# Edge units placed by layer, node lookup in five batches, and Sign matrices on ScalarE

## What was changed

Each layer has an order of its own. Layer one keeps the old one. In layers two and three only 8 plain units stand in front, and the other 50 stand between the edge units, two or three behind each. In layer one, the 40 gathers that find the edge nodes come in five batches of 8, one gather a slot, each batch just ahead of the edge units that need it (slots 5 to 12, 17 to 24, 29 to 36, 41 to 48, 53 to 60); VectorE works out each batch for itself, and the stores into the table of slots follow batch by batch (from slot 22, ending in slot 77; before, one a slot from slot 21 to 60). For the second count ScalarE makes the two matrices of a tile as signs, -1 and 1, where VectorE made them as 0 and 1; TensorE then has two products a tile in place of three, and VectorE corrects for the signs in the table.

```diff
+    def spread(lead):
+        left = len(plain_units) - lead - 1
+        order = plain_units[:lead]
+        for i, tiles in enumerate(edge_units):
+            order += [tiles, *plain_units[lead + left * i // len(edge_units):lead + left * (i + 1) // len(edge_units)]]
+        return order + plain_units[-1:]
+
+    LEADS = [18, 8, 8]
+    ORDERS = [spread(lead) for lead in LEADS]
...
+    MADE_AT = [{tiles[0]: l * UL + pos for pos, tiles in enumerate(order)} for l, order in enumerate(ORDERS)]
+    EDGE_AT = [MADE_AT[l][tiles[0]] for l in range(L) for tiles in edge_units]
...
-        NODE_SLOT = 1
-        NODES_A_SLOT = 4
-        KNOWN_SLOT = NODE_SLOT + -(-ET // NODES_A_SLOT)
-        PUT_SLOT = TABLE_SLOT + 6
-        PUTS_A_SLOT = 1
+        BATCH = 8
+        BATCHES = -(-ET // BATCH)
+        KNOWN_SLOT = [EDGE_AT[BATCH // 2 * b] - 4 for b in range(BATCHES)]
+        NODE_SLOT = [KNOWN_SLOT[t // BATCH] - BATCH - 1 + t % BATCH for t in range(ET)]
+        PUT_SLOT = [KNOWN_SLOT[t // BATCH] + BATCH + t % BATCH for t in range(ET)]
...
             def load_h(u):
-                source = u.no - UL
+                source = MADE_AT[u.l - 1][u.tiles[0]]
...
+            def count_signs(i):
+                pe.wait_ge(split_out, i + 1)
+                begin, end = i % ET == 0, i % ET == ET - 1
+                pe.matmul(signs_a, ones_short[:], tiles_above[i % HB], start=begin, stop=end)
+                pe.matmul(signs_b, places_from[i % HB], tiles_above[i % HB], start=begin, stop=end).then_inc(counted, 1)
...
+            def sign_tile(t):
+                i = ET + t
+                act.wait_ge(counted, i - HB + 1)
+                nc.scalar.activation(tiles_above[i % HB], tile_row, ACT.Sign, bias=key_hi[1][:, t:t + 1])
+                nc.scalar.activation(places_from[i % HB], place_row, ACT.Sign,
+                                     bias=key_lo[1][:, t:t + 1]).then_inc(split_out, 1)
...
+                for t in range(ET):                       # ScalarE, between center() and square(u, 0)
+                    if T == COUNT_SLOT + t // COUNTS_A_SLOT:
+                        if t == 0:
+                            act.wait_ge(keys_known, 1)
+                        sign_tile(t)
...
                 if u.edge:
-                    pool.wait_ge(nodes_known, 2)
+                    pool.wait_ge(nodes_known, 2 + u.tiles[-1] // BATCH)
...
                 for t in range(ET):                       # GpSimd
-                    if T == NODE_SLOT + t // NODES_A_SLOT:
+                    if T == NODE_SLOT[t]:
                         ...
                         pool.indirect_dma_start(node_found[:, t:t + 1], None, node_dram,
-                                                bass.IndirectOffsetOnAxis(rank_row[:, t:t + 1], 0)).then_inc(nodes_found, 16)
-                    if T == PUT_SLOT + t // PUTS_A_SLOT:
+                                                bass.IndirectOffsetOnAxis(rank_row[:, t:t + 1], 0)).then_inc(nodes_found[t // BATCH], 16)
+                    if T == PUT_SLOT[t]:
...
-            def find_edge_nodes():
-                dve.wait_ge(nodes_found, 16 * ET)
+            def find_edge_nodes(b):
+                at = slice(BATCH * b, min(BATCH * (b + 1), ET))
+                dve.wait_ge(nodes_found[b], 16 * len(range(ET)[at]))
...
+            then(nc.vector.tensor_scalar(key_hi[1][:], key_hi[1][:], -1.0, -0.5, ALU.mult, ALU.add))
+            nc.vector.tensor_scalar(key_lo[1][:], key_lo[1][:], -1.0, 0.5, ALU.mult, ALU.add).then_inc(keys_known, 1)
...
-                for i in range(ET):                       # VectorE, between normal() and add_bias(u, 0)
-                    if T == COUNT_SLOT + i // COUNTS_A_SLOT:
-                        split_tile(ET + i)
...
-                if T == KNOWN_SLOT:
-                    find_edge_nodes()
+                for b in range(BATCHES):
+                    if T == KNOWN_SLOT[b]:
+                        find_edge_nodes(b)
                 if T == TABLE_SLOT:
-                    then(nc.vector.tensor_scalar(table[:], slot_no, total[:, 0:1], None, ALU.add))
+                    then(nc.vector.tensor_scalar(table[:], slot_no, total[:, 0:1], float(-EP // 2), ALU.add, ALU.add))
                     dve.wait_ge(counted, 2 * ET)
-                    then(nc.vector.tensor_tensor(table[:], table[:], count_a, ALU.subtract))
-                    nc.vector.tensor_tensor(table[:], table[:], count_b, ALU.add).then_inc(prep, 1)
+                    for part_, scale in ((signs_a[:, 0:NT], -0.25), (signs_a[:, 1:NT + 1], -0.25),
+                                         (signs_b[:, 0:NT], 0.25), (signs_b[:, 1:NT + 1], -0.25)):
+                        then(nc.vector.scalar_tensor_tensor(table[:], part_, scale, table[:], ALU.mult, ALU.add))
```

More of the change, by code:

```diff
@@ L40, in build_program @@
     plain_units = [tuple(range(t, min(t + 2, NT))) for t in range(ET, NT, 2)]
[L41 to L47, removed]
-    UNITS = L * UL
-    AHEAD = [sum(len(t) for t in ORDER[:i]) for i in range(UL)]
+    UL = len(edge_units) + len(plain_units)
+    UNITS = L * UL
+    def spread(lead):
[6 more added lines that the diff above has]
+    ORDERS = [spread(lead) for lead in LEADS]
+    LEAD = LEADS[0]
+    AHEAD = [[sum(len(t) for t in order[:i]) for i in range(UL)] for order in ORDERS]
+    MADE_AT = [{tiles[0]: l * UL + pos for pos, tiles in enumerate(order)} for l, order in enumerate(ORDERS)]
+    EDGE_AT = [MADE_AT[l][tiles[0]] for l in range(L) for tiles in edge_units]
     class Unit:
@@ L58, in __init__ @@
             self.l, self.pos = divmod(no, UL)
-            self.tiles = ORDER[self.pos]
+            self.tiles = ORDERS[self.l][self.pos]
             self.n = len(self.tiles)
             self.edge = self.tiles[0] < ET
-            self.ahead = NT * self.l + AHEAD[self.pos]
+            self.ahead = NT * self.l + AHEAD[self.l][self.pos]
             self.upto = self.ahead + self.n
@@ L194, in build_program @@
         count_a, count_b = ps_s[0][:, 0:NT], ps_s[1][:, 0:NT]
+        signs_a, signs_b = ps_s[0][:, 0:NT + 1], ps_s[1][:, 0:NT + 1]
+        W_SLOT = {1: 3, 2: 24, 3: 32, 4: 40, 5: 48}
+        W_DIAG = (2, 4)
+        BATCH = 8
[3 more added lines that the diff above has]
+        PUT_SLOT = [KNOWN_SLOT[t // BATCH] + BATCH + t % BATCH for t in range(ET)]
+        COUNT_SLOT = 0
+        COUNTS_A_SLOT = 3
+        TABLE_SLOT = COUNT_SLOT + 1 + -(-ET // COUNTS_A_SLOT)
+        SRC_AHEAD = 6
+        assert NODE_SLOT[0] > 1 and TABLE_SLOT < LEAD - 2 and PUT_SLOT[0] > TABLE_SLOT + 3
+        assert PUT_SLOT[-1] + 2 < EDGE_AT[len(edge_units)] - SRC_AHEAD
         ident_in_sem, const_in_sem = sem("ident_in_sem"), sem("const_in_sem")
@@ L205, in build_program @@
         rowtab_stored, node_stored, slot_stored = sem("rowtab_stored"), sem("node_stored"), sem("slot_stored")
-        nodes_found, slots_put, src_found = sem("nodes_found"), sem("slots_put"), sem("src_found")
+        nodes_found = [sem(f"nodes_found{b}") for b in range(BATCHES)]
+        slots_put, src_found, keys_known = sem("slots_put"), sem("src_found"), sem("keys_known")
         nodes_known, table_turned, table_done = sem("nodes_known"), sem("table_turned"), sem("table_done")
@@ L223, in build_program @@
         o_root, o_move, o_done = sem("o_root"), sem("o_move"), sem("o_done")
-        W_SLOT = {1: 3, 2: 24, 3: 32, 4: 40, 5: 48}
-        W_DIAG = (2, 4)
-        NODE_SLOT = 1
-        NODES_A_SLOT = 4
-        KNOWN_SLOT = NODE_SLOT + -(-ET // NODES_A_SLOT)
-        COUNT_SLOT = 0
-        COUNTS_A_SLOT = 3
-        TABLE_SLOT = COUNT_SLOT + 1 + -(-ET // COUNTS_A_SLOT)
-        PUT_SLOT = TABLE_SLOT + 6
-        PUTS_A_SLOT = 1
-        SRC_AHEAD = 6
-        assert KNOWN_SLOT < LEAD - 4 and TABLE_SLOT < LEAD - 2
-        assert PUT_SLOT + -(-ET // PUTS_A_SLOT) < UL + LEAD - SRC_AHEAD
         def rows(dram, u):
@@ L340, in count_tile @@
                 above, from_ = tiles_above[i % HB], places_from[i % HB]
-                begin, end = i % ET == 0, i % ET == ET - 1
+                begin, end = i == 0, i == ET - 1
                 pe.matmul(count_a, ones_short[:], above[:, 0:NT], start=begin, stop=False)
@@ L434, in tensor_program @@
                             pe.wait_ge(table_done, 1)
-                        count_tile(ET + i)
+                        count_signs(ET + i)
                 if ahead.exists:
@@ L510, in take_sum_high @@
                 if u.eno > 0:
-                    before = Unit(u.no - (3 if u.tiles[0] > 0 else UL - 3 * (len(edge_units) - 1)))
+                    before = Unit(EDGE_AT[u.eno - 1])
                     act.wait_ge(z_ready, before.ahead + j + 1)
                 nc.scalar.copy(sT_hi[j][:], sumT[j][:]).then_inc(e_high, 1)
+            def sign_tile(t):
[4 more added lines that the diff above has]
+                                     bias=key_lo[1][:, t:t + 1]).then_inc(split_out, 1)
             def out_mean(u):
@@ L673, in gpsimd_program @@
```

(39 more changed lines are left out.)

## The program it belongs to

```python
def _sage_conv(h, src, dst, Wl, bl, Wr):
    msg = h[src]
    s = jax.ops.segment_sum(msg, dst, num_segments=N_NODES)
    cnt = jax.ops.segment_sum(jnp.ones((src.shape[0], 1), h.dtype), dst, num_segments=N_NODES)
    agg = s / jnp.maximum(cnt, 1.0)
    return agg @ Wl.T + bl + h @ Wr.T
...
    for Wl, bl, Wr, g, b in params:          # three layers
        h = residual + _sage_conv(h, src, dst, Wl, bl, Wr)
        h = _layer_norm(h, g, b)
        h = _prelu(h, a_prelu)
        residual = h
...
    x = _layernorm(x + gnn(x, edge_index, ...), axis=-1)
```

## The kernel as it stood

| what | us |
|---|---|
| median of three runs | 2182.62 (2179.12 to 2182.93) |
| profiled execution | 2179.82 |
| span of its profile | 2178.0 |
| TensorE matmul busy | 2056.2 (94%) |
| VectorE busy | 1725.8 (79%) |
| GpSimd busy | 1513.2 (69%) |
| ScalarE busy | 1186.9 (54%) |
| TensorE idle from 0 to 200 us | 50.7 |
| TensorE waiting for the compares in layer one | 32.5 |
| TensorE idle from 400 to 700 us (layer one, edge units) | 0 |
| TensorE idle from 800 to 1400 us (layer two) | 0 |
| TensorE idle from 1450 to 1600 us (layer three, plain units) | 18.4 |

### One profiled run, no edit

The page is one execution under the profiler, slowest core; times in us unless marked ns, Lnnn a source line. Parts: engine busy times, 40 slices in busy tenths (PEclk is TensorE's granted clock), DMA queues, the critical chain, the costliest instruction groups (busy, mean ns, idle before and its releaser), DMA issues.

```text
span 2178.0 us, 31040 instructions
## 1 busy us (share of the span) xinstructions
PE 2056.2 (94%) x10342; PEld 1694.7 (78%) x10342; DVE 1725.8 (79%) x2656; ACT 1186.9 (54%) x2485; POOL 1513.2 (69%) x1198
## 2 busy tenths in 40 slices
PE   6779999999999999999999999998899999999990
PEld 4557888888888888888888888876788888888880
DVE  7659798899877788777777777767888888988873
ACT  3424455445444455444444444467777777777774
POOL 2887788888876556555555555467888888888875
PEclk8889999999999999999999999999999999999995
DMA  5346666666676445444444444354555555555542
GB/s 181 131 143 217 213 222 215 220 225 208 207 213 208 170 155 177 153 145 145 145 149 151 148 151 151 117 197 170 182 200 203 193 194 198 197 195 195 201 145 80
DMA packets 180942, 387.46 MB, mean 178 GB/s; under 512 B 20107, under 2 KB 20552, under 8 KB 180782
## 3 DMA queue, kind: packets, MB, share of 16 engines
q1 hardware_dynamic: 142222, 271.80, 36.6%
q0 software_dynamic: 38560, 113.67, 15.7%
HBM read 220.81 MB, written 164.79 MB: 177 GB/s over the span
## 4 chain that ended last, share of the span: by engine, by line
PE 57%; POOL 24%; issue 15%; DVE 3%; ACT 1%; DMA 0%; POOLq 0%; SPq 0%; ACTq 0%; DVEq 0%
PE ps_z L374 47%; POOL out L655 9%; PE ps_t L355 6%; POOL y L638 3%; PE ps_s L367 3%; POOL orstd L644 3%; POOL rstd L632 3%; POOL omove L647 2%; POOL node_found L673 2%; POOL msg L626 2%; DVE y L762 1%; POOL hin L603 1%; DVE sumT L716 0%; PE ps_s L342 0%; DVE ps_z L754 0%
## 5 line engine op out<-in xcount | busy, mean ns | idle before, releaser
L374 PE MATMUL ps_z<-w_hi,hT_hi 128*128 128x512 f32 x1884 | 767.5, 407 | 1.6 <-DVE y L762 1.6
L638 POOL TENSOR_TENSOR y<-y,shift 128x1024 f32<-128x1024 f32 (+1 forms) x237 | 576.4, 2432 | 270.8 <-DVE y L762 268.8
L374 PE MATMUL ps_z<-w_lo,hT_hi 128*128 128x512 f32 x1884 | 750.3, 398 | 0.0
L374 PE MATMUL ps_z<-w_hi,hT_lo 128*128 128x512 f32 x1884 | 748.2, 397 | 0.0
L488 ACT ACTIVATE junk<-ps_z 128x512 f32<-128x512 f32 x471 | 279.7, 595 | 700.6 <-DVE ps_z L754 683.5
L767 DVE SCALAR_TENSOR_TENSOR hout<-hout,slope_less,y 128x1024 f32<-128x1024 f32 (+1 forms) x237 | 472.3, 1993 | 18.6 <-ACT hout L503 18.6
L374 PEld LDWEIGHTS ps_z<-w_hi,hT_lo 128*128 128x128 f32 x1884 | 357.0, 189 | 86.4
L374 PEld LDWEIGHTS ps_z<-w_lo,hT_hi 128*128 128x128 f32 x1884 | 358.2, 190 | 76.5
L374 PEld LDWEIGHTS ps_z<-w_hi,hT_hi 128*128 128x128 f32 x1884 | 358.9, 190 | 75.3 <-DVE y L762 2.0
L762 DVE SCALAR_TENSOR_TENSOR y<-ps_z,rstd,gain 128x512 f32<-128x512 f32 x471 | 330.1, 741 | 84.1 <-POOL rstd L632 84.1
L754 DVE TENSOR_TENSOR ps_z<-ps_z,bias_rows 128x512 f32<-128x512 f32 x314 | 215.0, 694 | 209.6 <-PE ps_z L374 209.4
(11 more groups left out here) (127 smaller groups left out, 2246.6 us busy)
## 6 DMA issues: line engine op xcount, KB each, us to landing
h_scratch<-hout SPq DMA_DIRECT2D x156, 512.0 KB, 3.0
hin<-h_scratch SPq DMA_DIRECT2D x156, 512.0 KB, 4.4
x_by_slot<-hin SPq DMA_DIRECT2D x78, 512.0 KB, 3.5
o_sb<-x_by_slot SPq DMA_DIRECT2D x78, 512.0 KB, 3.7
rowtab<-edge_row_table SPq DMA_DIRECT2D x60, 256.0 KB, 4.6
stage<-in_WrT SPq DMA_DIRECT2D x3, 1024.0 KB, 7.9
stage<-in_WlT SPq DMA_DIRECT2D x3, 1024.0 KB, 7.0
hin<-in_x,node_get POOLq DMA_INDIRECT x157, 3.6
```

What stands on the lines that cost most here:

```text
L374: mm = pe.matmul(acc, a[:, k, :], ww[:, k, :], start=start, stop=stop and k == KC - 1 and a is a_lo)
L638: nc.gpsimd.tensor_tensor(y[u.r2][:, 0:u.n, :], y[u.r2][:, 0:u.n, :], moved, ALU.add).then_inc(shifted, 1)
```

## Expected

The prediction took GpSimd to bound layer one's start and layer three's edge units, and TensorE layer two. Its terms summed as 2182.6 - 37 + 4 = 2150 us, range 2132 to 2167.

## Timing with the edit

About level: a run takes 0.43% less time than it did.

The changed kernel takes 2171.78 us (2170.0 to 2172.29), against 2180.89 for the kernel before in the same rounds: a ratio of 0.9957, with a 95% interval of 0.9946 to 0.9969. It is faster by 9 us, where 33 were forecast.

A forecast was written before the change was run, and what follows sets the result against it.

The forecast's parts named there:

- Step one: Start of layer one: 13 units at 7.6 us each take 99 us for 135.8, a gain of 37 us.
- Step two: Rest of layer one: GpSimd has room for some 32 gathers; 3 us given back, plus 1 us for keys.
- Step three: Layers two and three: the new order moves nothing and shortens none of GpSimd's instructions in layer three; counted as zero.
- The strongest way to a slower kernel: Layer one: moved gathers saturate GpSimd's edge stretch, Sign operations hold start near 11 us a unit; 2225 us, slower 0.04.

## Looking back

### Why the prediction was wrong

**The main cause.** The kernel gained only 9 us, because the gathers of node_found (the lookup of the edge nodes) that were taken out of the start were put into a stretch where GpSimd could not take them without delaying the unit's own rstd (the reciprocal root of the variance, which VectorE needs to normalise the unit). The start (units 0 to 18) gained 36.1 us; among the edge units of layer one (units 18 to 66) 21.0 us were given back, as VectorE waited 39.1 us for rstd there, for 2.5 before. With the gathers alone moved back to the start that stretch fell from 450.4 to 432.0 us, for 429.4 in the kernel before, and with each moved gather issued twice it rose to 488.9.

**Step one, the start: right in size, not in its reason.** Forecast were 37 us of gain less 1 us for the keys; measured are 36.1, with 0.5 us lost ahead of it. The forecast allowed 7.6 us a unit and not 6, because six Sign operations of ScalarE stay in the loop from unit to unit. Units 0 to 18 do take 7.6 us on average, but on the chain from 63 to 147 us of the changed kernel stands no ScalarE instruction at all: GpSimd's gathers, its add of the shift and rstd make it up with VectorE, in 6.92 us a unit without a gather of node_found and 7.78 us with one. So the size was in part luck. Nor did the forecast say that neither part of the change is worth much alone: with the compares left on VectorE and only the gathers moved, the start gained 12.4 us; with the Sign matrices and the gathers left in place it gained 0.3; together 36.1. Each of the two paced the start as soon as the other was gone. The estimate of 0.4 us for a Sign operation held (0.41 and 0.39).

**Step two, the rest of layer one: this step failed.** The forecast said that GpSimd had room among the edge units, because the rstd behind a shift takes 1.73 us, of which it took about 1 us for a hidden wait; only slots with both a gather and a store were to overrun that room, and 3 us were to be given back. It was 21.0. That second is no free time. In the kernel before, in units 18 to 59, rstd takes over 1.5 us in 26 units, and in all 26 VectorE's prelu is running at that time, while the variance that rstd needs is there already. One of them, on the timeline of VectorE and then of GpSimd (kernel before):

```profile
554.41 3.94 DVE L767 SCALAR_TENSOR_TENSOR hout<-hout,slope_less,y 128x1024 f32<-128x1024 f32 x1
```

```profile
554.84 2.42 POOL L638 TENSOR_TENSOR y<-y,shift 128x1024 f32<-128x1024 f32 x1
```

The variance was written by 555.56 and GpSimd's add ended at 557.26; prelu, which takes 1.28 us undisturbed, then ran on to 558.35, and rstd, begun at 557.20, ended at 558.93. Where GpSimd comes later in the unit, the same second is paid by a gather or a store instead; the kernel after, VectorE and then GpSimd:

```profile
591.08 1.28 DVE L797 SCALAR_TENSOR_TENSOR hout<-hout,slope_less,y 128x1024 f32<-128x1024 f32 x1
```

```profile
591.29 1.96 POOL L710 DMA_INDIRECT slot_of_node<-slot_int,node_put  x1 [0.30 <-issue]
```

The store takes 1.96 us where it takes 1.01 undisturbed. The room that GpSimd really had is the time in which it waited for the variance. In units 18 to 66 that is, first with the gathers alone put back to the start and then in the changed kernel (us in total, times, longest us):

```profile
POOL rstd L662 <- ACT veps L511: 49.5, 27, 3.4
```

```profile
POOL rstd L662 <- ACT veps L511: 19.9, 11, 2.8
```

The 32 gathers took 43.2 us of GpSimd there, and 9.8 us passed just ahead of them: 53.0 us. The waits gave way by 29.6 us, and the 48 rstd, in which the forecast saw its room, by 4.2 us (60.8 to 56.6). That leaves 19.2 us, and the stretch grew by 18.4. Of what is left of the waits, 10.8 us stand in units 26, 38, 50 and 62, which have no such gather beside them, so slots with a gather and no store had next to no room left either. In the kernel before, the waits in these units were 22.7 us, and nine of its stores left the stretch with the change. That prelu holds GpSimd, and GpSimd's add holds prelu, is read from the traces, and no run here changed it by itself.

The Trainium skill, on the page SBUF — State Buffer, section "Who interferes with whom", says that VectorE and GpSimd share a pair of ports, that a VectorE instruction with two inputs in SBUF, or one in a mode that uses both ports, excludes a GpSimd instruction that reads SBUF, and that the later one waits in full. The traces agree that one of the two waits in full: prelu went from 1.28 to 3.94 us beside a GpSimd add of 2.42. By their rows it is not always the later one: prelu's row starts 0.43 us ahead of the add's. The Trainium skill's page Perfetto Trace Analysis, section "GPSIMD Engine Instruction", says that a GpSimd span is better not believed and that instructions are to be timed by the spacing from start to start. By that rule rstd takes 1.91 us here, to the start of the next gather at 559.11, and there is no room between them; that prelu is what fills it, the row of prelu shows.

**Step three, layers two and three: right for two, wrong for three.** Layer two moved by 0.3 us (units 66 to 158), as forecast. For layer three the reading that GpSimd, not TensorE, sets the pace among the edge units held, and so did the conclusion that spreading them cannot help. But zero was too good: with three plain units between the edge units, a group takes 38.33 us on GpSimd, where 37.5 were to be expected. With the old order put back in both layers, layer three took 713.1 us instead of 720.3 and the kernel 2166.01 instead of 2171.78.

**The sum.** Forecast: -37 for the start, +4 for the rest of layer one with the keys and 0 for layers two and three, which gave 2150 us. Measured in the traces: -36.1 at the start, +0.5 ahead of it, +21.0 in layer one, +0.3 and +6.4 behind, -7.9 in all, and the span went from 2178.0 to 2170.1. The 18 us too few in the rest of layer one and the 6.4 us in layer three together are more than the 17 us from 2150 to the upper end of the range, 2167. The strongest way to a slower kernel, as it was named, was this very mechanism, GpSimd saturated among the edge units; it came at about half the size given there, without the slow start that was coupled to it.

### What to carry to other kernels

Work moved out of a stretch has to be costed where it lands: take the time in which that engine really waits for an input in the slots concerned (here some 30 us), not the length of its instructions over their usual length, and set the full price of the moved work (here 53 us of GpSimd's time) against it. A long instruction may be paying for another engine's. Two savings on one loop need not add, since the second may be worth nothing until the first is made; and an order that balances an engine off the critical path, as TensorE was in layer three, buys nothing and may shift other work into a worse slot.

### What the runs showed of the hardware

A small VectorE operation can take twelve times its length when it meets GpSimd's elementwise add: a bf16 compare of 128x128 went from 0.25 to 3.06 us, and a subtraction of 128x8 elements, 0.17 us otherwise, took 3.07 (kernel after):

```profile
599.54 3.07 DVE L766 TENSOR_TENSOR fcol<-dcol,offs 128x8 f32<-128x8 f32 x1
602.65 0.17 DVE L767 TENSOR_TENSOR fcol<-fcol,is_end 128x8 f32<-128x8 f32 x1
```

GpSimd's add of the shift stood from 600.16 to 602.58. It was not slowed itself in these places (2.36 to 2.43 us); the one that gave way was VectorE. It can be the other way round: in layer three of the changed kernel the add that begins at 1759.29 took 3.38 us, and prelu kept its length:

```profile
1759.13 1.27 DVE L797 SCALAR_TENSOR_TENSOR hout<-hout,slope_less,y 128x1024 f32<-128x1024 f32 x1
```

An indirect gather or store gave way to prelu in the same way, by about 1 us (a store 1.96 us for 1.01, a gather of node_found 1.89 for 0.95).
